# Whole 32-bit gated products in two feed-forwards, with loads and weight tests moved

### Which function is being tuned?

```python
def ffn(x, w1_w, w1_s, w2_w, w2_s, h1_w, h1_s, h2_w, h2_s, w3_w, w3_s):
    h = silu(x @ w1_w.T * w1_s) * (x @ w2_w.T * w2_s)      # 128 -> 512
    h = gelu(h @ h1_w.T * h1_s, approximate=False)          # 512 -> 512
    h = gelu(h @ h2_w.T * h2_s, approximate=False)          # 512 -> 512
    return h @ w3_w.T * w3_s                                # 512 -> 128

x = x + 0.5 * ffn(layernorm(x))
x = x + attn_block(layernorm(x))    # causal attention, 16 heads, and a silu-gated inner feed-forward
x = x + 0.5 * ffn(layernorm(x))     # x: (8, 512, 128) float32
```

### What does the change do?

The gated layers of both outer feed-forwards multiply whole float32 weights with the whole float32 transpose, one product for each chunk and weight. The flag, the tests, the rounded copies of w1 and w2 and the branch around their products go. The first transpose is copied by ScalarE, the second by VectorE. In the first feed-forward the second transpose comes behind the first chunk. GpSimd rounds all pieces of h1 and h2; VectorE tests h2b in place of ScalarE. Loads after h2b wait for products of layer h1 and for y. FOUND and FLAGS keep only h1 and h2. The rest of the diff renames or removes what these hunks no longer use.

```diff
@@ -248,18 +247,25 @@
     def act_xT(self, act, layer, j, weight):
         name = ("xT", layer, j)
         self.ring.wait_filled(act, name)
-        kw = {} if weight is None else {"scale": weight}
-        act.activation(self.b.xT[:, j, HI], self.ring.bank(name, SH), ACT.Copy, **kw).then_inc(self.xT_hi.sem, 1)
+        act.activation(self.b.xT[:, j, HI], self.ring.bank(name, SH), ACT.Copy,
+                       scale=weight).then_inc(self.xT_hi.sem, 1)
 
     def dve_xT(self, dve, layer, j, weight):
         name = ("xT", layer, j)
-        bank, hi = self.ring.bank(name, SH), self.b.xT[:, j, HI].bitcast(F32)
         self.xT_hi.wait(dve, (layer, j))
-        if weight is None:
-            last = self.nc.vector.tensor_tensor(self.b.xT[:, j, LO], bank, hi, ALU.subtract)
-        else:
-            last = self.nc.vector.scalar_tensor_tensor(self.b.xT[:, j, LO], bank, weight, hi, ALU.mult, ALU.subtract)
-        last.then_inc(self.ring.reader(name), 1)
+        self.nc.vector.scalar_tensor_tensor(self.b.xT[:, j, LO], self.ring.bank(name, SH), weight,
+                                            self.b.xT[:, j, HI].bitcast(F32), ALU.mult,
+                                            ALU.subtract).then_inc(self.ring.reader(name), 1)
+
+    def act_xT_whole(self, act, j):
+        name = ("xT", "a", j)
+        self.ring.wait_filled(act, name)
+        act.activation(self.b.xTw[:, j], self.ring.bank(name, SH), ACT.Copy).then_inc(self.ring.reader(name), 1)
+
+    def dve_xT_whole(self, dve, j):
+        name = ("xT", "a", j)
+        self.ring.wait_filled(dve, name)
+        self.nc.vector.tensor_copy(self.b.xTw[:, j], self.ring.bank(name, SH)).then_inc(self.ring.reader(name), 1)
 
 
     def pe_gated(self, pe, layer, j, weights, parts, chunks=range(KC)):
@@ -272,22 +278,13 @@
                                      start=(n == 0), stop=(n == len(parts) - 1))
                 last.then_inc(self.ring.filled, 1)
 
-    def pe_gated_by_flag(self, pe, layer, j, weights, raws, inexact, chunks=range(KC)):
-        self.ring.wait_read(pe, ("xT", layer, j))
+    def pe_gated_whole(self, pe, j, weights, chunks=range(KC)):
+        self.ring.wait_read(pe, ("xT", "a", j))
         for c in chunks:
-            cols = slice(c * P, (c + 1) * P)
-            with pe.If(inexact != 0):
-                for kind, raw in zip("au", raws):
-                    bank = self.ring.pe_take(pe, (layer, kind, j, c), SH)
-                    pe.matmul(bank, raw[:, cols], self.b.xT[:, j, HI].bitcast(F32), start=True, stop=False)
-                    pe.matmul(bank, raw[:, cols], self.b.xT[:, j, LO].bitcast(F32), start=False,
-                              stop=True).then_inc(self.ring.filled, 1)
-            with pe.Else():
-                for kind, w in zip("au", weights):
-                    bank = self.ring.pe_take(pe, (layer, kind, j, c), SH)
-                    pe.matmul(bank, w[:, cols], self.b.xT[:, j, HI], start=True, stop=False)
-                    pe.matmul(bank, w[:, cols], self.b.xT[:, j, LO], start=False,
-                              stop=True).then_inc(self.ring.filled, 1)
+            for kind, w in zip("au", weights):
+                bank = self.ring.pe_take(pe, ("a", kind, j, c), SH)
+                pe.matmul(bank, w[:, c * P:(c + 1) * P], self.b.xTw[:, j], start=True,
+                          stop=True).then_inc(self.ring.filled, 1)
...
@@ -443,9 +440,8 @@
 def first_uses():
 
     ring = cycle([0, 1, 2, 3, 4])
-    uses = [(("xT", "a", 0), "dve", 5), (("xT", "a", 1), "dve", 6)]
-    for j in range(HALVES):
-        uses += gated_uses("a", j, range(KC), ring)
+    uses = [(("xT", "a", 0), "act_xT", 5)] + gated_uses("a", 0, range(XT_AFTER), ring) + [(("xT", "a", 1), "dve", 6)]
+    uses += gated_uses("a", 0, range(XT_AFTER, KC), ring) + gated_uses("a", 1, range(KC), ring)
     for layer, j in (("h1", 0), ("h1", 1), ("h2", 0)):
...
-KEEP_CLOCK = {"start": 12, "xT f": 2, "flag w": 4, "hT 0": 2, "qkv 1": 3, "hT 1": 2, "qkv 3": 5, "max": 6,
+KEEP_CLOCK = {"start": 10, "xT f": 2, "hT 0": 2, "qkv 1": 3, "hT 1": 2, "qkv 3": 5, "max": 6,
               "cT 0": 1, "wo 0": 2, "wo": 3, "xT ia": 4, "xT a": 4}
+XT_AFTER = 1
...
             @block.sync
             def _(sp):
                 sp.dma_start(x[:, :, :].rearrange("p i d -> p (i d)"), x_in).then_inc(loaded["x"], 16)
-                sp.dma_start(raw["w2"], ffn_w12[1]).then_inc(loaded["w2"], 16)
-                for (name, (t, k)), landed in zip(pieces.items(), ("w1", "w2", "h1a", "h1b")):
+                sp.dma_start(w1[:, :], ffn_w12[0]).then_inc(loaded["w1"], 16)
+                sp.dma_start(w2[:, :], ffn_w12[1]).then_inc(loaded["w2"], 16)
+                for (name, (t, k)), landed in zip(pieces.items(), ("x", "w1", "h1a", "h1b")):
                     sp.wait_ge(loaded[landed], 16)
                     src = ffn_h[("h1", "h2").index(t)][:, k * HID:(k + 2) * HID]
                     sp.dma_start(raw[name], src).then_inc(loaded[name], 16)
+                A.wait_filled(sp, ("h1", 0, 2))
                 sp.dma_start(w3[:, :, :].rearrange("p k o -> p (k o)"), ffn_w3).then_inc(loaded["w3"], 16)
                 sp.dma_start(s3[:, :], ffn_s3.to_broadcast([P, D])).then_inc(loaded["s3"], 16)
                 sp.dma_start(norms[:, :], attn_norms).then_inc(loaded["norms"], 16)
+                A.wait_filled(sp, ("h1", 1, 0))
                 sp.dma_start(wa[:, :], attn_qkvo).then_inc(loaded["wa"], 16)
                 sp.dma_start(tab[:, :], tables).then_inc(loaded["tables"], 16)
+                A.wait_filled(sp, ("h1", 1, 3))
                 for n in range(2):
                     sp.dma_start(raw[f"iw{n}"], attn_w13[n]).then_inc(loaded["iw"], 16)
+                A.wait_filled(sp, ("y", 0))
                 sp.dma_start(iw2[:, :, :].rearrange("p k o -> p (k o)"), attn_w2).then_inc(loaded["iw2"], 16)
                 for j in range(HALVES):
                     C.wait_read(sp, ("y", j))
@@ -1001,10 +989,13 @@
                 pool.wait_ge(consts, 1)
                 for j in range(HALVES):
                     ln[0].pool_factor(pool, j)
-                for name in POOL_HI:
+                weights_hi(pool, "h1a", g.tensor_copy, pool_hi)
+                f1.pool_gated(pool, 0, [0])
+                weights_hi(pool, "h1b", g.tensor_copy, pool_hi)
+                f1.pool_gated(pool, 0, range(1, KC))
+                f1.pool_gated(pool, 1)
+                for name in ("h2a", "h2b"):
                     weights_hi(pool, name, g.tensor_copy, pool_hi)
-                for j in range(HALVES):
-                    f1.pool_gated(pool, j)
                 pool_constants(pool)
                 for j in range(HALVES):
                     ln[1].pool_factor(pool, j)
@@ -1030,24 +1021,20 @@
 
             @block.scalar
             def _(act):
-                act.dma_start(raw["w1"], ffn_w12[0]).then_inc(loaded["w1"], 16)
                 act.dma_start(scales[:, :, :], ffn_scales).then_inc(loaded["scales"], 16)
                 act.wait_ge(dve_consts, 1)
                 act_table(act, ACT.Silu)
-                act_weights(act, "w1")
-                act_weights(act, "w2")
-                f1.act_xT(act, "a", 0, None)
-                f1.act_xT(act, "a", 1, None)
+                f1.act_xT_whole(act, 0)
                 act.wait_ge(loaded["scales"], 16)
-                f1.act_gated(act, 0, scales[:, 0], {2: lambda: act_weights(act, "h1b")})
+                f1.act_gated(act, 0, scales[:, 0])
                 f1.act_gated(act, 1, scales[:, 0], {KC - 1: lambda: act_table(act, ACT.Gelu)})
-                act_low_halves(act, "h2b")
                 for j in range(HALVES):
                     for c in range(KC):
                         f1.act_h1(act, j, c, scales[:, 2])
                 for j in range(HALVES):
                     for c in range(KC):
                         f1.act_h2(act, j, c, scales[:, 3])
+                act.wait_ge(loaded["norms"], 16)
                 act_hT(act, 0)
                 act_table(act, ACT.Exp)
                 act.wait_ge(consts, 1)
@@ -1088,8 +1075,8 @@
                         f2.act_inner(act, j, c)
                         if (j, c) == (0, 1):
                             f2.act_xT(act, "ia", 1, norms[:, 1:2])
-                f2.act_xT(act, "a", 0, None)
-                f2.act_gated(act, 0, scales[:, 0], {1: lambda: f2.act_xT(act, "a", 1, None)})
+                f2.act_xT_whole(act, 0)
+                f2.act_gated(act, 0, scales[:, 0])
                 f2.act_gated(act, 1, scales[:, 0], {KC - 1: lambda: act_table(act, ACT.Gelu)})
                 for j in range(HALVES):
                     for c in range(KC):
@@ -1106,33 +1093,32 @@
                 dve.wait_ge(loaded["x"], 16)
                 for j in range(HALVES):
                     ln[0].dve_moments(dve, j, xh[j])
-                dve_low_halves(dve, "w1")
-                ln[0].dve_normalise(dve, 0, fb.xn[:, 0], xh[0], True).then_inc(f1.xn_ready.sem, 1)
```

(101 more changed lines are left out.)

### What does the profiler show before the change?

How to read it: one execution, slowest core, us unless ns; L and a number is a source line. 1 busy time by engine, 2 the same in 40 slices (tenths; PEclk the granted TensorE clock), 3 DMA queues, 4 the chain that set the end, 5 groups by cost and what they waited for, 6 DMA issues and landing times.

```text
span 151.9 us, 3269 instructions; the slowest of 8 cores (148.5 to 151.9 us)
## 1 busy us (share of the span) xinstructions
PE 129.6 (85%) x923; PEld 97.7 (64%) x926; DVE 81.1 (53%) x205; ACT 91.3 (60%) x200; POOL 35.3 (23%) x65
## 2 busy tenths in 40 slices
PE   4659675999986789999999999886599967899993
PEld 1127565999953547567548555444299845899992
DVE  1376657750366849989957931022364758463011
ACT  3313889875256589768847849648352238997420
POOL 5031533000246560002413304140220113300000
PEclk9965999999999999999999999999999999999999
DMA  2587481000000000000000000000000000000002
GB/s 53 178 251 203 156 261 44 0 4 4 0 4 0 2 0 0 2 4 0 2 0 4 0 0 4 0 0 0 0 6 0 0 4 2 4 4 4 4 0 69
DMA packets 2613, 4.85 MB, mean 32 GB/s; under 512 B 672, under 2 KB 1056, under 8 KB 2592
## 3 DMA queue, kind: packets, MB, share of 16 engines
q1 hardware_dynamic: 2304, 4.30, 9.2%
q10 hardware_dynamic: 288, 0.27, 0.7%
HBM read 4.30 MB, written 0.26 MB: 30 GB/s over the span
## 4 chain that ended last, share of the span: by engine, by line
PE 68%; ACT 10%; issue 9%; DVE 7%; DMA 3%; POOL 1%; DVEq 0%; ACTq 0%; POOLq 0%
PE psum L374 21%; PE psum L846 9%; PE psum L408 7%; PE psum L880 6%; PE psum L806 5%; ACT wide L791 5%; PE psum L271 4%; PE psum L288 3%; DMA x<-in_x 3%; PE psum L289 2%; PE psum L779 2%; PE psum L808 2%; PE psum L688 2%; PE psum L245 2%; PE psum L729 1%
## 5 line engine op out<-in xcount | busy, mean ns | idle before, releaser
L374 PE MATMUL psum<-wide,h 128*128 128x256 f32 x256 | 32.0, 285 | 2.4 <-issue 2.4
L374 PEld LDWEIGHTS psum<-wide,h 128*128 128x128 f32 x256 | 31.0, 191 | 3.1 <-issue 3.0
L815 DVE TENSOR_REDUCE neg_max<-psum 128x1 f32<-128x384 f32 (+3 forms) x44 | 25.7, 636 | 4.4 <-PE psum L808 3.9
L857 ACT ACTIVATE place<-psum 128x512 f32<-128x512 f32 x40 | 22.3, 617 | 9.3 <-PE psum L846 8.8
L806 PE MATMUL psum<-wide,qT 128*128 128x512 f32 (+1 forms) x44 | 18.0, 426 | 0.6 <-ACT qT L785 0.4
L846 PE MATMUL psum<-qT,wide 128*128 128x384 f32 (+2 forms) x64 | 17.9, 356 | 0.3
L868 POOL TENSOR_SCALAR_AFFINE_SELECT place<-place 128x512 f32<-128x512 f32 x16 | 10.0, 635 | 35.1 <-ACT place L857 35.1
L688 PE MATMUL psum<-zero 128*128 128x512 bf16 x47 | 15.1, 452 | 2.1 <-DVE ones L1105 2.0
L178 POOL TENSOR_TENSOR ln_factor<-ln_base,exponent 128x2 f32<-128x2 f32 x8 | 5.6, 704 | 33.2 <-DVE ln_base L158 32.9
L288 PE MATMUL psum<-xT,w 128*128 128x256 f32 x32 | 10.1, 339 | 3.4 <-DVE xT L259 1.9
L398 ACT ACTIVATE hy<-psum,scales 128x256 f32<-128x256 f32 x16 | 7.6, 475 | 8.8 <-PE psum L374 8.6
(11 more groups left out here) (105 smaller groups left out, 209.8 us busy)
## 6 DMA issues: line engine op xcount, KB each, us to landing
raw_h<-in_ffn_h SPq DMA_DIRECT2D x4, 512.0 KB, 4.8
place<-in_attn_w SPq DMA_DIRECT2D x2, 256.0 KB, 7.8
raw_w<-in_ffn_w ACTq DMA_DIRECT2D x1, 256.0 KB, 5.0
x<-in_x SPq DMA_DIRECT2D x1, 256.0 KB, 4.8
raw_w<-in_ffn_w SPq DMA_DIRECT2D x1, 256.0 KB, 5.2
w<-in_ffn_w SPq DMA_DIRECT2D x1, 256.0 KB, 5.1
wa<-in_attn_qkvo SPq DMA_DIRECT2D x1, 256.0 KB, 7.5
iw<-in_attn_w SPq DMA_DIRECT2D x1, 256.0 KB, 8.9
```

Of the source, the lines that this page charges most:

```text
L374: last = pe.matmul(bank, w[:, k, cols], self.b.H[:, j, src, k, dp], start=(k == 0 and dp == HI), stop=(k == KC - 1 and dp == LO))
L815: v.tensor_reduce(neg_max[:, c % 2, i, r0:r0 + n], seen, AX_X, ALU.max, negate=True).then_inc(X.read["dve"], 1)
L857: act.activation(PT[:, c % 2, u], psum[:, score_bank(n), :], ACT.Exp, scale=SCALE).then_inc(exps, 1)
```

### How fast was the old version?

| | us |
|---|---|
| measured, median of 3 (152.99 to 156.35) | 153.01 |
| profiled execution | 153.51 |
| its span, slowest core | 151.9 |
| spans of the 8 cores | 148.5 to 151.9 |
| PE, ACT, DVE, POOL busy | 129.6, 91.3, 81.1, 35.3 |
| ScalarE silu of a chunk, L296, mean of 16 | 0.466 |
| ScalarE copy to fp32r, L302, mean of 16 | 0.410 |

### Faster or slower?

The kernel now needs 0.72% more time.

| | before | after |
|---|---|---|
| median of 41 runs, us | 154.47 | 154.44 |
| lowest to highest, us | 151.94 to 165.68 | 153.66 to 164.24 |
| ratio, 95% interval | | 1.0072, 1.0056 to 1.0088 |
| profiled execution, us (all 8 spans) | 153.51 (148.5 to 151.9) | 154.37 (150.8 to 152.8) |
| GpSimd, VectorE, ScalarE, TensorE busy, us | 35.3, 81.1, 91.3, 129.6 | 38.5, 80.5, 87.7, 134.7 |

No gain: the changed kernel is 0.6 to 0.9% slower by the ratio. The ratio uses runs within 1.5% of the fastest of each kernel, and as the kernel before scatters over several us and the changed one over about one, it compares with the quicker executions of before, while the medians over all runs are equal.

The account below looks back on a forecast made before the run. The prediction took TensorE to set the end around both changed stretches. From 153.0 us it took 2.4 for the first stretch and 0.5 for the last feed-forward, giving 150.1 us, range 148.2 to 151.9.

Parts of the forecast that it names:

- The flag's wait: First feed-forward, layer h1: VectorE tests h2b near 27 us, TensorE wants the result near 26; about 0.8 us lost.
- the low clock: First feed-forward, 8 to 15 us: granted clock 0.5 to 0.6 doubles a gated chunk to about 1.75 us, some two chunks.
- The gap in h1: Middle of h1, first feed-forward: TensorE's 1.65 us wait for its own instructions behind loads should go, as later loads wait.
- The start of the first feed-forward: Gated products from about 10.0 us instead of 12.87; h1 near 19.7 instead of 21.25, 1.5 us earlier.
- Whole 32-bit products: Gated layers: a 256-column product takes about 0.45 us, a chunk of two 0.87 to 0.9 us against 0.48.
- the last stretch: Last feed-forward: product starts about 121.9 instead of 123.32, chunks and transpose reach 129.6 instead of 130.07 us; -0.5 us.

### Why was the prediction wrong?

**The outcome and its main cause.** The forecast was 2.9 us faster, 150.1 us from a base of 153.0 (three runs; over 41 the kernel before took 154.47). The kernel came out level in the medians (154.44 against 154.47 us) and 0.7% slower by the ratio. In the mean of the cores layer h1 starts 2.4 us earlier, where 1.5 was forecast, but from there to y it takes 3.1 us longer, where 0.85 less was forecast (1.65 less for a gap, 0.8 more for a flag), so that y starts 0.7 later. The main cause is the place of the two tests of h2, VectorE's passes over the low bits of its weights; their result, the flag of h2, decides a branch of TensorE. They stand among VectorE's h1 steps, the flag comes 8.65 us behind the start of h1, and TensorE, through six chunks in 5.9, stands 2.75 us for it and then works at a lower granted clock. With only the two tests moved ahead of the h1 steps the kernel took 151.06 us; with them put back where they were before, one on ScalarE, 151.81. Both lie inside the range of the forecast (148.2 to 151.9).

**The flag's wait was seen, and sized at 0.8 us. This is the step that failed.** The forecast let VectorE's test of the second part of h2 end near 27 us and TensorE ask for the flag near 26. The wait cost 2.75 us of idleness, 0.3 more until the products ran, and the clock. Two of the numbers were off. TensorE arrived at 25.1 us, not 26, as h1 started sooner and ran without a gap. The test of h2b ended at 27.6, not near 27, because VectorE's first two h1 steps took 2.37 us together under GpSimd's copies of h2, which the change moved to that engine at that time; with these copies moved ahead of GpSimd's last splits the steps took 0.45 and 0.42, the flag came 1.2 us sooner, and the kernel took 153.50 us. The Trainium skill, in "SBUF — State Buffer", section "SBUF: two separate sides", says that VectorE, in an operation with two SBUF inputs among others, and GpSimd take a shared pair of ports as an exclusive lock for a whole instruction; the trace agrees: the first slow step has two SBUF inputs, and took 1.21 us beside a copy of about 1.2, where the same step alone took 0.42.

**The clock behind the wait was left out.** The forecast counted the low clock only where it stood in the trace before, at 8 to 15 us, and not that a new wait makes a new one. In the four microseconds behind the wait the granted clock was 0.70 (part of it at 1.2 GHz instead of 2.4), and 64 products took 9.42 us. With the same wait filled by products of zeros they took 7.94, and the kernel 152.79 us: 1.65 less.

**The gap in h1 was read right.** TensorE's 1.65 us of unexplained waiting in the middle of h1 was put down to its own instructions, queued behind the loads, and forecast to go. It went with the held loads: 48 products run in 5.9 us. It was worth less than counted, as 1.65 us was the slowest core's gap and the eight cores' mean is 1.0. With early tests and the loads no longer held, a gap of 0.3 to 4.16 us came back on all eight cores and the kernel took 155.19 us instead of 151.06. That it is the instruction stream rests on this: no bank and no data were waited for, only loads were changed, and the gap keeps time with a transfer of 16 KiB on an instruction queue. In the kernel before and in the one with early tests and free loads, wherever a core has the gap, it ends 1.3 to 1.7 us behind that transfer's landing, though the landing itself moves by several us. With early tests and held loads the transfer lands 2.3 to 2.9 us behind the start of h1, with free loads 4.1 to 8.0. The trace does not name the engine that the queue serves. The Trainium skill, in "Runtime: NRT & Kernel Launch", section "Instruction fetch mechanics", says that a sequencer fetches its instructions in blocks of 16 KiB by a DMA queue of its own, and that the cost of crossing from one to the next is mostly hidden. The trace agrees with the size; the cost was not hidden here, up to 4.16 us.

**The start of the first feed-forward won more than forecast, for a reason half seen.** Gated products were forecast from 10.0 us and came at 8.6 on the slowest core; h1 was forecast at 19.7 (the forecast's own terms, 10.0 and two chunks of 1.75, six of 0.88 and 0.6, add up to 19.4) and came at 19.2 there, 18.1 in the mean. Of the 2.4 us won in the mean, 1.2 is the load of x: it landed in 3.2 us instead of 4.4, and w1 is no longer loaded at the same moment from a second queue. In the changed kernel and the five variants of it that were run the load of x took 2.8 to 3.6 us on every core; no run changed that alone. The forecast looked at the engines alone.

**Whole 32-bit products: the price was right, the gain of the last stretch was not.** In the last feed-forward the change was to bring 0.5 us and brought none (9.51 us from the inner feed-forward's last product to h1, 9.46 before). The products started 1.14 us behind the transpose, near the forecast, but a chunk took 0.95 us (24 instructions in 5.68 us by the chain) instead of 0.88, and TensorE waited 0.34 us for the second half. TensorE's busy time rose by 5 us in all, part of it at the low clock. A whole product of 256 columns takes about 0.47 us, four times the 0.12 of a product of rounded operands.

**What stays open.** From the end of y to attention's first products with V the chain of core 2 is 0.4 us longer after the change (34.91 us against 34.51), where the order of the program was not changed. No run was spent on it. Nor did any run put the rounded products back alone; that they did not cost the gain is read from the two runs with the tests moved, which keep the whole products and take 151.06 and 151.81 us.

### What carries over to other kernels?

A test or a flag off the critical path has a deadline: the moment at which the engine that branches on it arrives. Put it where its engine is idle, ahead of the steps that recur, and count a new wait of TensorE together with the slower clock behind it, here 2.75 us and another 1.5. Loads with time to spare are worth holding back from a stretch in which an engine is still fetching its program; holding them took away both the gap and most of the scatter from run to run. Such a gap shows as an engine waiting for nothing in mid-stream, behind busy DMA engines, and its end follows the landing of a transfer on an instruction queue.

### What did the runs show of the hardware that was not expected?

- A wait of TensorE of 1.54 us was enough for a fall of the clock on seven of eight cores (64 products in 9.41 to 9.44 us), and the same wait left it up on the eighth (7.93). A wait of 1.95 us, for ScalarE with one test on it, brought it down on four cores of eight, and one of 1.1 us, with both tests early on VectorE, on none. With 2.57 us of zero products in a wait of 2.8 us the 64 products took 7.93 to 8.16 us on all eight.
- TensorE can stand for 4.16 us with no wait that the profile shows when loads keep the DMA engines busy just before (193 GB/s in the 5 us ahead of it); the 16 KiB of instructions that landed 1.4 us ahead of its end had landed 8.0 us behind the start of h1, against 2.3 to 2.9 with the loads held.
- The load of x took 2.9 to 3.6 us on the eight cores of the changed kernel; in the kernel before, with another load of 256 KB issued at the same instant from a second queue, it took 3.6 to 5.2. No run changed that alone.
